# Reordered ends of a gated cross-attention and FFN kernel: first slots, first loads, last slots and the place of the FFN weight steps

## What was changed

At the start: the first load of x brings two batches instead of six (the next four are a load of their own on the other queue); ScalarE and not VectorE copies the first pair's second bank and the second pair's second bank; the first two products of two key projections are issued ahead of the wait for the low weights; both value projections come ahead of the second half of the first scores, and VectorE copies both values first. In the last slots (no jobs for a next pair): the fourth inverse is first, the turned copy and the addition of y stand ahead of the fourth mask, one of two value copies is ScalarE's. The FFN weights' rounding, LoRA terms and the groups' statistics are in other slots.

```diff
--- before.py
+++ after.py
@@ -91,13 +91,14 @@
         gbias = sb("gbias", [P, 2, P])
         Wf = sb("Wf", [P, 2, FF])
         Wt = sb("Wt", [P, 2, FF])
+        rowmin = sb("rowmin", [P, 2, HEADS])
         W1_hi = sb("W1_hi", [P, FF], F32R)
         W1_lo = sb("W1_lo", [P, FF], F32R)
         W2T = sb("W2T", [P, CHUNKS, P])
         factors = sb("factors", [P, 2 * P + FF])
         wrow = sb("wrow", [2, P])
 
-        rowmin = sb("rowmin", [P, 2, HEADS])
+
         rowsum = sb("rowsum", [P, 2, HEADS])
         invsum = sb("invsum", [P, 2, HEADS])
         stats = sb("stats", [P, 4, 6])
@@ -128,13 +129,13 @@
         A, T, O = (A0, A1, A2, A3), (T0, T1), (O0, O1)
 
         FIRST_BANKS = (O0, O1, T0, T1, A2, A3, O0, O1)
-        FIRST_V, CENTRED = (T0, O0), (A0, A1)
-        LORA, LORA_SLOTS = (O0[:, P:P + FF // 2], O1[:, 0:FF // 2]), (21, 28)
+        FIRST_V, CENTRED = (T0, T1), (A0, A1)
+        LORA, LORA_SLOTS = (O0[:, P:P + FF // 2], O1[:, 0:FF // 2]), (23, 29)
         TURN_X = (O1, O1, O1, O0, O1, O0, O1, O0)
 
-        (ld_wq0, ld_wq1, ld_wk0, ld_wk1, ld_x0, ld_x1, ld_xc0, ld_xc1, ld_xc2, ld_xc3, ld_mask0, ld_mask, ld_wv0,
+        (ld_wq0, ld_wq1, ld_wk0, ld_wk1, ld_x0, ld_x1, ld_x2, ld_xc0, ld_xc1, ld_xc2, ld_xc3, ld_mask0, ld_mask, ld_wv0,
          ld_wv1, ld_wo, ld_bias, ld_gate, ld_ffn, ld_lora, ld_bfc) = (sem(n) for n in (
-             "ld_wq0", "ld_wq1", "ld_wk0", "ld_wk1", "ld_x0", "ld_x1", "ld_xc0", "ld_xc1", "ld_xc2", "ld_xc3",
+             "ld_wq0", "ld_wq1", "ld_wk0", "ld_wk1", "ld_x0", "ld_x1", "ld_x2", "ld_xc0", "ld_xc1", "ld_xc2", "ld_xc3",
              "ld_mask0", "ld_mask", "ld_wv0", "ld_wv1", "ld_wo", "ld_bias", "ld_gate", "ld_ffn",
              "ld_lora", "ld_bfc"))
 
@@ -185,6 +186,7 @@
             sp.dma_start(maskb[:, 0:4 * P], maskb_v[:, 0:4 * P].to_broadcast([P, 4 * P]))\
                 .then_inc(ld_mask0, 16)
             sp.dma_start(XC[:, 4 * P:8 * P], xc[:, 4 * P:8 * P]).then_inc(ld_xc1, 16)
+            sp.dma_start(X[:, 2 * P:6 * P], x[:, 2 * P:6 * P]).then_inc(ld_x1, 16)
             sp.dma_start(gates[:, 0:1], g_xattn.rearrange("(a b) -> a b", a=1)
                          .to_broadcast([P, 1])).then_inc(ld_gate, 16)
             sp.dma_start(gates[:, 1:2], g_ffn.rearrange("(a b) -> a b", a=1)
@@ -195,7 +197,7 @@
                          .to_broadcast([P, P])).then_inc(ld_bias, 16)
             sp.dma_start(XC[:, 8 * P:16 * P], xc[:, 8 * P:16 * P]).then_inc(ld_xc2, 16)
             sp.dma_start(Wo_sb[:, :, :], Wo.rearrange("p (q d) -> p q d", d=P)).then_inc(ld_wo, 16)
-            sp.dma_start(X[:, 6 * P:], x[:, 6 * P:]).then_inc(ld_x1, 16)
+            sp.dma_start(X[:, 6 * P:], x[:, 6 * P:]).then_inc(ld_x2, 16)
             sp.dma_start(XC[:, 16 * P:], xc[:, 16 * P:]).then_inc(ld_xc3, 16)
             sp.dma_start(maskb[:, 4 * P:], maskb_v[:, 4 * P:].to_broadcast([P, (BATCHES - 4) * P]))\
                 .then_inc(ld_mask, 16)
@@ -337,14 +339,15 @@
 
             for b in range(LAST + LEAD, BATCHES + 1):
                 slot(LOOPS, b - LAST)
-                if b in (24, 28, 31):
-                    group_rstd((24, 28, 31).index(b))
-                if b in (26, 30, 32):
-                    group_resid((26, 30, 32).index(b))
-                if b == 24:
+                if b in (20, 26, 32):
+                    group_rstd((20, 26, 32).index(b))
+                if b in (22, 28):
+                    group_resid((22, 28).index(b))
+                if b == 26:
                     weight_1_lo()
-                if b == 29:
+                if b == 30:
                     weight_2()
+            group_resid(2)
             for c in range(3, GROUPS):
                 group_rstd(c)
                 group_resid(c)
@@ -353,7 +356,7 @@
         def _(act):
             act.dma_start(Wq_raw[:, HALF:], Wq[:, HALF:]).then_inc(ld_wq1, 16)
             act.dma_start(Wk_raw[:, 0:HALF], Wk[:, 0:HALF]).then_inc(ld_wk0, 16)
-            act.dma_start(X[:, 0:6 * P], x[:, 0:6 * P]).then_inc(ld_x0, 16)
+            act.dma_start(X[:, 0:2 * P], x[:, 0:2 * P]).then_inc(ld_x0, 16)
             act.dma_start(Wv_raw[:, HALF:], Wv[:, HALF:]).then_inc(ld_wv1, 16)
 
             def weights_hi(hi, raw, n, loaded):
@@ -390,10 +393,17 @@
                 return act.activation(qk[:, 0, j], FIRST_BANKS[j][:, :].rearrange("p (a t) -> p a t", a=2),
                                       ACT.Copy)
 
-            def second_copy():
-                act.wait_ge(qk_done, FEATS + 1)
-                act.activation(qk[:, 1, 0], A0[:, :].rearrange("p (a t) -> p a t", a=2), ACT.Copy)\
-                    .then_inc(qk_out, 4)
+            def second_copies():
+                for j in range(2):
+                    act.wait_ge(qk_done, FEATS + j + 1)
+                    act.activation(qk[:, 1, j], A[j][:, :].rearrange("p (a t) -> p a t", a=2),
+                                   ACT.Copy).then_inc(qk_out, 2)
+
+            def last_values(i, c):
+                w = 2 * (c % 2)
+                act.wait_ge(v_done, 4 * (2 * i + c // 2) + w + 1)
+                act.activation(v[:, c // 2 % 2, w // 2, 0:512], A[LAST_JOBS.index(("v", 0))][:, :], ACT.Copy)\
+                    .then_inc(v_out, 1)
 
             def jobs(i, c, some):
                 for n in some if pair_there(i, c, 1) else ():
@@ -422,11 +432,13 @@
                 if filler:
                     filler()
                 if first:
-                    second_copy()
+                    second_copies()
                 elif not second:
                     jobs(i, c, (0, 1))
                 if second:
                     jobs(i, c, (3, 4))
+                if there(i, c) and not pair_there(i, c, 1):
+                    last_values(i, c)
                 if there(i, c):
                     exps(i, c, 2)
                 if not (first or second):
@@ -436,7 +448,8 @@
             weights_hi(Wk_hi, Wk_raw, 0, ld_wk0).then_inc(w_hi, 1)
             wq_hi(1).then_inc(w_hi, 1)
             weights_hi(Wk_hi, Wk_raw, 1, ld_wk1).then_inc(w_hi, 1)
-            first_copy(0).then_inc(qk_out, 2)
+            first_copy(0).then_inc(qk_out, 1)
+            first_copy(1).then_inc(qk_out, 1)
             first_copy(2).then_inc(qk_out, 2)
             weights_hi(Wv_hi, Wv_raw, 0, ld_wv0).then_inc(wv_hi, 1)
             weights_hi(Wv_hi, Wv_raw, 1, ld_wv1).then_inc(wv_hi, 1)
@@ -467,7 +480,7 @@
                 act.activation(hid[:, c % 2, f], A[f][:, :], ACT.Gelu, bias=bfc[:, f:f + 1])\
                     .then_inc(f_gelu, 1)
 
-            fillers = {22: weight_1_hi, 31: lambda: turned_hi(0), 32: lambda: turned_hi(1)}
+            fillers = {24: weight_1_hi, 31: lambda: turned_hi(0), 32: lambda: turned_hi(1)}
             for b in range(LAST + LEAD, BATCHES + 1):
                 slot(LOOPS, b - LAST, fillers.get(b))
             act.wait_ge(ld_bfc, 16)
@@ -558,56 +571,61 @@
 
             def first_slot():
 
+                values_copy(0, 0, 0)
+                values_copy(0, 0, 1)
                 mask_max(0, 0, 2)
+                inverse(0, 0, 0)
                 mask_max(0, 0, 3)
-                batch_bias(0, 1)
-                inverse(0, 0, 0)
                 inverse(0, 0, 1)
-                second_copy(1)
                 second_copy(2)
                 second_copy(3)
-                values_copy(0, 0, 0)
-                values_copy(0, 0, 1)
-                inverse(0, 0, 2)
-
-            def slot(i, c, filler=None, early=None):
+                batch_bias(0, 1)
+
+            def slot(i, c, filler=None, early=None, front=None):
                 second = isinstance(i, int) and 4 * i + c == 1
                 if there(i, c - 2):
                     headT_copy(i, c - 2, 0)
                     headT_copy(i, c - 2, 1)
+                if front:
+                    front()
+                soon = not pair_there(i, c, 1)
+                if soon and there(i, c - 1):
+
+                    inverse(i, c - 1, 3)
                 if there(i, c):
                     mask_max(i, c, 0)
-
-                soon = not pair_there(i, c, 1)
-                if (second or soon) and there(i, c - 1):
-                    inverse(i, c - 1, 3)
+                if second:
+                    inverse(0, 0, 2)
                 if there(i, c):
                     mask_max(i, c, 1)
                 if there(i, c - 1):
-                    if not (second or soon):
+                    if not soon:
                         inverse(i, c - 1, 3)
                     probT_copy(i, c - 1, 1)
                 if there(i, c):
                     mask_max(i, c, 2)
+                if soon and there(i, c - 1):
+                    probT_copy(i, c - 1, 3)
+                    add_y(i, c - 2)
+                if there(i, c):
                     mask_max(i, c, 3)
                 if there(i, c + 1):
                     batch_bias(i, c + 1)
                 if there(i, c):
                     inverse(i, c, 0)
-                if there(i, c - 2) and pair_there(i, c, 1):
```

(64 more changed lines are left out.)

## What the kernel has to compute

```python
# x, ctx: (32, 128, 128); Wq, Wk, Wv: (128, 1024); Wo: (1024, 128)
qh, kh, vh = heads(layernorm(x) @ Wq), heads(ctx @ Wk), heads(ctx @ Wv)
dots = qh @ kh.T * 64 ** -0.5              # mask and causal: the lowest float
x = x + tanh(g_xattn) * (softmax(dots) @ vh @ Wo + bo)

def qat_lora_linear(x, W, b, A, B):
    return x @ fake_quant(W).T + b + 2.0 * (x @ A.T) @ B.T
h = gelu(qat_lora_linear(layernorm(x), W_fc, b_fc, A_fc, B_fc))     # 128 -> 512
x = x + tanh(g_ffn) * qat_lora_linear(h, W_proj, b_proj, A_proj, B_proj)
```

## Baseline

| | us |
|---|---|
| median of 3 runs (lowest, highest) | 447.93 (447.75, 448.79) |
| the profiled execution | 447.54 |
| its span in the trace | 445.7 |

### Its profile

The page is one execution under the profiler, slowest core; times in us unless marked ns, Lnnn a source line. Parts: engine busy times, 40 slices in busy tenths (PEclk is TensorE's granted clock), DMA queues, the critical chain, the costliest instruction groups (busy, mean ns, idle before and its releaser), DMA issues.

```text
span 445.7 us, 13339 instructions
## 1 busy us (share of the span) xinstructions
PE 439.2 (99%) x4454; PEld 404.1 (91%) x4454; DVE 349.4 (78%) x1637; ACT 323.6 (73%) x1260; POOL 209.6 (47%) x223
## 2 busy tenths in 40 slices
PE   8999999999999999999999999999999999999997
PEld 6889999999999999999999999999999988889897
DVE  4898787888878787889788888888988899745441
ACT  5788877777777777777778887877777777744531
POOL 3575554535453545363636455356555455412420
PEclk9999999999999999999999999999999999999999
DMA  7960000000000000000000000000000000001102
GB/s 232 397 270 2 3 2 1 0 0 0 0 0 0 0 0 1 1 1 2 2 2 1 1 3 1 2 2 2 1 3 2 2 2 2 1 0 49 47 25 73
DMA packets 4659, 12.71 MB, mean 29 GB/s; under 512 B 896, under 2 KB 1536, under 8 KB 4352
## 3 DMA queue, kind: packets, MB, share of 16 engines
q1 hardware_dynamic: 4032, 10.88, 6.4%
q10 hardware_dynamic: 576, 1.18, 0.8%
HBM read 9.96 MB, written 2.10 MB: 27 GB/s over the span
## 4 chain that ended last, share of the span: by engine, by line
PE 92%; DVE 4%; DMA 1%; ACT 1%; issue 1%; POOL 0%; SPq 0%; DVEq 0%; POOLq 0%
PE A L839 14%; PE O L874 13%; PE T L854 13%; PE O L886 13%; PE A L792 11%; PE A L794 10%; PE A L793 10%; PE T L1050 6%; DVE prob L525 2%; DMA prob<-in_L_xattn_Wk 1%; PE O L1019 1%; DVE v L498 0%; DVE qk L556 0%; ACT prob L376 0%; POOL Wk_lo L286 0%
## 5 line engine op out<-in xcount | busy, mean ns | idle before, releaser
L249 POOL TENSOR_TENSOR prob<-prob,invsum 128x512 f32<-128x512 f32 x128 | 133.5, 1046 | 178.1 <-DVE invsum L533 178.1
L376 ACT ACTIVATE prob<-prob,rowmin 128x128 f32<-128x128 f32 x512 | 198.4, 396 | 0.0
L525 DVE CUSTOM_DVE_ANT_0 prob<-A,bias,rstd 128x128 f32<-128x128 f32 x512 | 144.0, 348 | 20.2 <-PE A L839 19.7
L376 ACT ACTIVATION_READ_ACCUMULATOR prob<-prob,rowmin 128x1 f32 x512 | 100.3, 196 | 0.0
L385 ACT ACTIVATE probT<-T 128x512 f32<-128x512 f32 x64 | 37.7, 589 | 80.2 <-PE T L854 80.1
L854 PE MATMUL T<-ident,prob 128*128 128x128 f32 x512 | 68.8, 276 | 0.1
L839 PE MATMUL A<-qk 64*128 64x128 f32 x1024 | 66.2, 279 | 0.6 <-issue 0.3
L874 PEld LDWEIGHTS O<-probT,v 128*64 128x64 f32 x1024 | 55.3, 137 | 12.1 <-issue 12.1
L839 PEld LDWEIGHTS A<-qk 64*128 64x128 f32 x1024 | 59.9, 188 | 6.5 <-issue 5.6
L874 PE MATMUL O<-probT,v 128*64 128x128 f32 x1024 | 63.0, 276 | 0.4 <-DVE probT L539 0.4
L886 PE MATMUL O<-Wo_sb,headT 128*128 128x128 f32 x512 | 62.9, 275 | 0.0
(11 more groups left out here) (152 smaller groups left out, 705.4 us busy)
## 6 DMA issues: line engine op xcount, KB each, us to landing
XC<-in_xc SPq DMA_DIRECT2D x1, 3072.0 KB, 20.5
out<-X SPq DMA_DIRECT2D x7, 256.0 KB, 2.0
X<-in_x SPq DMA_DIRECT2D x1, 1664.0 KB, 13.5
XC<-in_xc SPq DMA_DIRECT2D x2, 256.0 KB, 6.0
XC<-in_xc SPq DMA_DIRECT2D x1, 512.0 KB, 9.5
Wo_sb<-in_L_xattn_Wo SPq DMA_DIRECT2D x1, 512.0 KB, 10.2
maskb<-in_mask_BxS_bf SPq DMA_DIRECT2D x1, 448.0 KB, 20.3
X<-in_x ACTq DMA_DIRECT2D x1, 384.0 KB, 6.7
```

The lines of the kernel that those rows point to most:

```text
L249: pool.tensor_tensor(pr, pr, invsum[:, c % 2, 4 * g:4 * g + 4].unsqueeze(2) .to_broadcast([P, 4, P]), ALU.mult).then_inc(prob_done, 1)
L376: e = act.activation(prob[:, c % 2, h, :], prob[:, c % 2, h, :], ACT.Exp, bias=rowmin[:, c % 2, h:h + 1], scale=-1.0, accum_out=rowsum[:, ...
L525: m = dve.tensor_tensor_reduce(prob[:, c % 2, h, :], A[g][:, n * P:n * P + P], bias[:, c % 2, :], rstd[:, k:k + 1], FMAX, ALU.add, ALU.min ...
```

## Timing with the edit

Run time stayed within half a per cent, down by 0.47%.

The changed kernel takes 445.91 us (median of 7 runs, 445.56 to 446.52) against 447.93 us (median of 7, 447.52 to 448.79) for the kernel before on the same chip: a ratio of 0.9953, 95% interval 0.9942 to 0.9964, so 1.6 to 2.6 us less. The profiled execution took 446.52 us, with a span of 444.5 us (445.7 before). The seven spans of the changed kernel lie between 443.5 and 444.5 us, and the profiled one is the longest of them.

The account below looks back on a forecast made before the run. The prediction took TensorE, busy 99% of the span, to bound the kernel. Seven TensorE gaps at the ends sum to 1.94 us; it counted 1.9 us of gain (0.4%) and predicted 446.0 us, range 444.7 to 447.8.

Parts of the forecast that it names:

- seven TensorE gaps at both ends: TensorE's idle at the start, in the second slot and in the last slots: 0.44, 0.31, 0.25, 0.15, 0.18, 0.38, 0.23; 1.94 us.
- TensorE bounds the kernel: Whole kernel: TensorE is busy 99% of the span and the middle loop is untouched, so closing end gaps shortens the whole.
- The last slots, sized as gaps of 0.38 and 0.23 us: Last slots: inverse 3, turned copy 3 and y come earlier, one value copy leaves VectorE; TensorE gaps 0.38 and 0.23 us.
- the moved FFN steps only use slack: FFN weight steps moved to other slots: claimed to use only slack; no size of their own given.
- The gaps before the first scores, 0.44 and 0.31 us: Start: partial key projections fill TensorE's 0.44 us wait for GpSimd; ScalarE takes a serial VectorE copy; 0.31 us before first scores.
- the values ahead of the second scores: Start: second values fill the 0.25 us wait, value copies use VectorE's idle; second slot's row-minima waits are 0.15 and 0.18 us.
- ScalarE's extra copies might cost more than the gaps gave: Early and last slots: copies delay the first two batches' exponentials, TensorE waits; about 449.5 us; chance of slower 0.08.
- a stop costs about 0.15 us more than its idle time: TensorE's stops: matmul ends are modelled, so seven stops give up to 1 us more, an estimate.
- The small first load of x: Start: claimed to matter little, since VectorE's statistics did not wait for the load; no size given.

## Afterwards

### Why the time came out as predicted, and which steps did not

The prediction was that closing seven TensorE gaps at both ends, 1.94 us in sum, would give 446.0 us. The kernel took 445.91 us instead of 447.93, a ratio of 0.9953 (0.9942 to 0.9964). **The main cause is TensorE's time in the last three slots: from attention 29 to 32 it went from 28.70 to 27.41 us.** The changes of the last slots and of the FFN steps alone, without anything at the start, gave a ratio of 0.9977 (0.9967 to 0.9986), and a span 1.2 us shorter. The second cause is the start: its first attention group came 22.53 us after the first projection instead of 23.38.

**That TensorE bounds the kernel, so that a gap closed at the ends shortens the whole: right.** The stretch between the ends stayed at 329.3 to 329.5 us in the kernel before and in the changed one, and what the ends gave came through to the end of the span.

**The last slots, sized as gaps of 0.38 and 0.23 us and a small addition for each stop: too small.** They gave 1.29 us. The three distances between attentions went from 9.70, 9.50 and 9.50 us to 9.17, 9.39 and 8.85. The first keeps its 9.17 when both value copies go back to VectorE, so the copy on ScalarE didn't give it; the earlier inverse, turned copy and addition of y are what remains, but they weren't undone alone. The traces show how they come in. An attention waits in the code for the turned copy and for the addition of y (`x_done`). VectorE made both behind its last masks in the kernel before, and ahead of the fourth masks in the changed kernel:

```profile
368.22 0.66 DVE L539 COPY probT<-T 128x512 f32<-128x512 f32 x1
368.80 0.28 DVE L552 TENSOR_TENSOR X<-O,X 128x128 f32<-128x128 f32 x1
```

```profile
367.09 0.69 DVE L552 COPY probT<-T 128x512 f32<-128x512 f32 x1
367.80 0.29 DVE L565 TENSOR_TENSOR X<-O,X 128x128 f32<-128x128 f32 x1
```

The attention behind them started 9.70 us behind the previous attention in the kernel before (at 369.30 us) and 9.17 us behind it in the changed one (at 369.08 us). The profile names the turned copy as what ended the wait before, but that copy was over at 368.88 us and the addition at 369.08. The next attention, too, started 0.22 us behind the end of the addition (378.80 behind 378.58), so the addition of y was more likely the last of the two; no run parted them. Of the last distance, 0.46 us come from the later statistics of the third FFN group (put back alone, it is 9.31 us) and 0.16 us from the value copy on ScalarE (put back alone, 9.01 us). The idle time that was read undercounts a stop, because the end of a matmul is modelled. The eight turned blocks ahead of the wait of 0.23 us, in the kernel before and in the changed one:

```profile
382.22 1.03 PE L854 MATMUL T<-ident,prob 128*128 128x128 f32 x8
```

```profile
381.86 1.03 PE L866 MATMUL T<-ident,prob 128*128 128x128 f32 x8
...
382.74 0.60 PE L1033 MATMUL O<-ident,XC 128*128 128x128 f32 x4
```

After, what follows starts 0.88 us behind the blocks' start; before it started at 383.49, so 1.27 us behind it: 0.39 us lost where 0.23 are shown. Starts, not idle times, give the size.

**That the moved FFN steps only use slack: wrong for one of them.** The statistics of the third group stood ahead of the copies of the attention's output, and in the kernel before TensorE's 0.23 us wait at 383.49 ends with such a copy. VectorE in the kernel before:

```profile
380.61 0.84 DVE L713 BATCH_NORM_STATS2 stats<-X 128x6 f32<-128x128 f32 x4
...
382.17 1.26 DVE L546 COPY headT<-O 128x512 f32<-128x512 f32 x2
```

That wait was counted as a gain of the new orders; it was the moved statistics that closed most of it. Of the 0.39 us that it cost, 0.24 come back when the statistics alone are put back (1.12 us from the blocks' start instead of 0.88).

**The gaps before the first scores, 0.44 and 0.31 us, closed by early key products and by a copy moved to ScalarE: right in size.** The first scores began 4.66 us after the first projection before and 3.80 us after. These 0.86 us are the whole gain of the start. (With the centring as quick as before, in the kernel with the new start and old last slots, the first scores came after 3.89 us and the first attention after 22.69, so the start is worth 0.7 us there.)

**That the values ahead of the second scores, with their copies on VectorE while it would idle, gain 0.25 us there and 0.15 and 0.18 us in slot 1: wrong in sum.** With only this order undone the kernel took 446.27 us, a ratio of 0.9954 against 0.9953 for the full change, and from the first scores to the first attention it took 18.74 us against 18.73. The order moves time from slot 1 to slot 0. From the first scores to the scores of slot 1 it takes 9.36 us with it and 9.15 without; from there to the first attention 9.37 us with it and 9.59 without. Counted from the first scores, the order lets the jobs of slot 0 begin 0.51 us earlier, but the fourth job needs the fourth mask, which ends 2.2 us after VectorE begins to mask the same scores (17.78 to 20.02). The lead becomes the stop of 0.18 us at 20.16, and the scores behind it need the copies that follow the last mask and the last job. In slot 1 VectorE no longer copies values ahead of its masks, and the first of the two gaps there, 0.15 us before, is closed. But it now waits for the scores (0.88 us before its first mask), so the stop at 25.33, as long as before, is not its lateness but the chain from scores to masks to jobs:

```profile
21.78 0.28 DVE L522 SCALAR_TENSOR_TENSOR bias<-maskb,causal 128x128 f32<-128x128 uint8 x1
22.95 0.35 DVE L538 CUSTOM_DVE_ANT_0 prob<-A,bias,rstd 128x128 f32<-128x128 f32 x1 [0.88 <-PE A L851]
```

**That ScalarE's extra copies might cost more than the gaps gave: it didn't happen.** ScalarE was full from 15 to 20 us (5.00 of 5 us, 4.91 before), and the first attention was still earlier. It took on two further copies at the start, not the three that were counted (and two in the last slots).

**Not in the sum: the place of the row-minima tile.** It moved ahead of the FFN weights, and the eight FFN groups came 6.77 us apart instead of 6.81; two kernels that differ only in that place show the same two distances. In the profiled executions, attention 32 to the end took 57.18 us instead of 57.40. No time of a whole kernel resolved this.

**The sum was right partly by offsetting errors.** About 0.6 us was counted for the values and slot 1, which gave nothing together, and the last slots gave about twice their gaps. The prediction did say that a stop costs about 0.15 us more than its idle time, and it was so (0.53 us for the gap of 0.38, 0.39 us for that of 0.23); its sum of 1.9 us leaves this out. Also, the parts alone (start 0.9991, last slots 0.9977) give 1.4 us, less than the 2.1 us of the whole (0.9953). The traces name 0.35 us of the difference: with the new start and the old last slots, VectorE stood idle for 0.50 us between two of its own statistics instructions, ahead of a copy that TensorE waited for, and the last distance was 9.85 instead of 9.50 us, in both kernels built so. Why it idles there is open; the new order has the statistics in another slot, and its last distance is 8.85 us. Another 0.22 us are the tile's place, which neither part had (57.40 against 57.18 us behind the last attention). The rest lies within the intervals. The small first load of x was not tried alone; in neither trace does VectorE's first use of x wait for its load.

### What to carry to other kernels

When one engine is busy 99% of the span, measure both ends by distances between the starts of the same instructions in two traces, since the idle times shown are too short. A piece that begins earlier gains only if what it waits for next moves too: follow it to the next point where the other engine sets the pace, here the fourth mask. Small fillers on a side engine belong behind the copy that the bounding engine waits for, even where that engine has slack on average (VectorE was busy 78%).

### What the runs showed of the hardware

The same four centring matmuls took 592 ns each in four of eight profiled executions. In the other four some took up to about 1061 ns, with starts 0.85 us apart instead of 0.43 and weight loads of 335 instead of 191 ns, and the first projection came 0.7 to 1.0 us later. The new start does not bring it on by itself: of six profiled kernels with that start, two were quick. Both with the old start were quick, but they are too few to say that it never happens there: the profiled 447.54 us of the kernel before lies low in its 447.01 to 448.81 us. So whether the new start makes it likelier stays open. This spread is half of the whole effect that was to be measured, and by itself it makes single spans unfit for comparison. The granted clock reads 1.00 for the stretch in both cases, though a factor of two is that between TensorE's two levels of 1.2 and 2.4 GHz:

```profile
6.00:7.00 1.00, 1.00 (x3) 0.41 (x2) 0.60 (x1) 0.00 (x0) 0.00 (x0) 1.00 1.01 342
```

(the changed kernel, stretch of 1 us: busy times of PE, PEld, DVE, ACT, POOL, then the granted clock, DMA share and GB/s). The Trainium skill, "TensorE: Matmul & The Clock Gate", section "What's actually happening", says that TensorE starts throttled to 1.2 GHz, that activity releases it, and that the number of slow matmuls varies from run to run. The spacing of 0.85 against 0.43 us would agree with that, but the granted clock of 1.00 in this stretch does not, so the cause of the slow matmuls stays open.

A tile of 128 bytes in each partition, moved ahead of the FFN weights, shortened the spacing of the FFN's 512-column matmuls from 0.233 to 0.229 us. Which of the tiles that moved with it matters, and why, was not tried.
